# One product per expert tile in float32r instead of bf16, in a Mamba-2 and mixture-of-experts kernel

## The diff under test

The selection matrix sel is float32r instead of bf16. The three bf16 parts of b3 are copied once, at the end of the split, to a float32r tile, and this tile is the moving operand of the b3 product. Values, shapes and the place of the product are the same. In the same diff the loops of the issue order over pairs 3 to 5 (0 to 6 for SyncE) are written out as plain calls, and the setup instructions are put into functions; the instructions of each engine and their order stay as they were, but for the new copy.

```diff
-        sel = sb("sel", [BR, NTILES], BF16)
+        sel = sb("sel", [BR, NTILES], F32R)
+        b3_row = sb("b3_row", [BR, D], F32R)
         b3_parts = sb("b3_parts", [BR, D], BF16)
...
                     link(nc.vector.tensor_copy(b3_parts[:, :], b3_left))
+                nc.vector.tensor_copy(b3_row[:, :], b3_parts[:, :])
...
                 nc.tensor.matmul(FX[:, TR:TR + 2 * D], sel[:, t:t + 1].to_broadcast([BR, P]),
-                                 b3_parts[:, :].unsqueeze(1).to_broadcast([BR, 2, D]), start=True, stop=False)
+                                 b3_row[:, :].unsqueeze(1).to_broadcast([BR, 2, D]), start=True, stop=False)
...
-            for i in range(3, 6):
-                if is_pair(i):
-                    turn_y(i, 1)
-                if is_tile(PT * i - 21):
-                    expert_turn(PT * i - 21)
-                if is_pair(i):
-                    inter(i, 2)
...
+            turn_y(3, 1)
+            expert_turn(3)
+            inter(3, 2)
...
```

More of the change, by code:

```diff
@@ L327, in _ @@
-            sp_.wait_ge(gates_out, 16)
+            store_gates()
             load_gates(0)
             load_x(2)
[L330 to L335, removed]
@@ new lines, in _ @@
+            load_b3()
+            store_dump()
+            load_gates(1)
+            store_x1(0)
+            reload_x(3)
+            load_gates(2)
+            store_x1(1)
+            reload_x(4)
+            load_gates(3)
+            store_x1(2)
+            load_rows(0)
+            load_weights(0)
+            reload_x(5)
+            load_rows(1)
+            load_weights(1)
+            load_rows(2)
+            load_gates(4)
+            load_rows(3)
+            load_rows(4)
+            load_weights(2)
@@ new lines, in _ @@
+            load_rows(5)
+            load_weights(3)
+            load_weights(4)
+            load_rows(6)
+            load_weights(5)
+            load_weights(6)
+            load_rows(7)
+            load_weights(7)
+            store_x1(3)
+            load_rows(8)
+            load_weights(8)
+            reload_x(6)
+            load_rows(9)
+            load_weights(9)
+            load_rows(10)
+            load_gates(5)
+            load_rows(11)
+            load_rows(12)
+            load_weights(10)
@@ new lines, in _ @@
+            load_rows(13)
+            load_weights(11)
+            load_weights(12)
+            load_rows(14)
+            load_weights(13)
+            load_weights(14)
+            load_rows(15)
+            load_weights(15)
+            store_x1(4)
+            load_rows(16)
+            load_weights(16)
+            reload_x(7)
+            load_rows(17)
+            load_weights(17)
+            load_rows(18)
+            load_gates(6)
+            load_rows(19)
+            load_rows(20)
@@ new lines, in _ @@
+            load_weights(18)
+            load_rows(21)
+            load_weights(19)
+            load_weights(20)
+            load_rows(22)
+            load_weights(21)
+            load_weights(22)
+            load_rows(23)
+            load_weights(23)
+            store_x1(5)
+            load_rows(24)
+            load_weights(24)
+            load_rows(25)
+            load_weights(25)
+            load_rows(26)
+            load_gates(7)
+            load_rows(27)
+            load_rows(28)
@@ new lines, in _ @@
+            scatter(1, 7)
+            power_norm1(5)
+            weight_by_dt(3, 2)
+            weight_by_decay(3, 2)
+            add_out(0)
+            scatter(2, 0)
+            weight_by_dt(3, 3)
+            scatter(2, 1)
+            add_out(1)
+            scatter(2, 2)
+            scatter(2, 3)
+            add_out(2)
+            second_weight(2)
+            scatter(2, 4)
+            add_out(3)
+            power_y(3)
+            scatter(2, 5)
+            add_out(4)
+            scatter(2, 6)
@@ new lines, in _ @@
+            power_norm2(3)
+            weight_by_dt(4, 0)
+            weight_by_decay(4, 0)
+            add_out(5)
+            weight_by_dt(4, 1)
+            weight_by_decay(4, 1)
+            scatter(2, 7)
+            add_out(6)
+            power_norm1(6)
+            weight_by_dt(4, 2)
+            weight_by_decay(4, 2)
+            add_out(7)
+            add_out(8)
+            scatter(3, 0)
+            weight_by_dt(4, 3)
+            scatter(3, 1)
+            add_out(9)
+            scatter(3, 2)
@@ new lines, in _ @@
+            scatter(3, 3)
+            add_out(10)
+            second_weight(3)
+            scatter(3, 4)
+            add_out(11)
+            power_y(4)
+            scatter(3, 5)
+            add_out(12)
+            scatter(3, 6)
+            power_norm2(4)
+            weight_by_dt(5, 0)
+            weight_by_decay(5, 0)
+            add_out(13)
+            weight_by_dt(5, 1)
+            weight_by_decay(5, 1)
+            scatter(3, 7)
+            add_out(14)
+            power_norm1(7)
@@ new lines, in _ @@
+            weight_by_dt(5, 2)
+            weight_by_decay(5, 2)
+            add_out(15)
+            add_out(16)
+            scatter(4, 0)
+            weight_by_dt(5, 3)
+            scatter(4, 1)
+            add_out(17)
+            scatter(4, 2)
+            scatter(4, 3)
+            add_out(18)
+            second_weight(4)
+            scatter(4, 4)
+            add_out(19)
+            power_y(5)
+            scatter(4, 5)
+            add_out(20)
+            scatter(4, 6)
+            power_norm2(5)
@@ new lines, in _ @@
+            decay_exp(3, 0)
+            decay_exp(3, 1)
+            masked_da(3, 3)
+            decay_exp(3, 2)
+            decay_exp(3, 3)
+            decay_exp(3, 4)
+            decay_exp(3, 5)
+            take_tokens(3, 0)
+            edge_exp(3)
+            decay_exp(3, 6)
+            decay_exp(3, 7)
+            weight_by_d(3, 0)
+            normalise2(2)
+            take_tokens(3, 1)
+            expert_input(0)
+            take_tokens(3, 2)
+            take_tokens(3, 3)
+            modulate2(2)
@@ new lines, in _ @@
+            conv_first(4, 0)
+            conv_first(4, 1)
+            weight_by_d(3, 1)
+            expert_silu(0)
+            take_yt(3, 0)
+            softplus_exp(4)
+            expert_input(1)
+            squares(3, 0)
+            load_payload(2)
+            second_tanh(2)
+            weight_by_d(3, 2)
+            expert_silu(1)
+            conv_first(4, 2)
+            expert_input(2)
+            conv_silu(4, 0)
+            conv_first(4, 3)
+            weight_by_d(3, 3)
+            expert_input(3)
@@ new lines, in _ @@
+            squares(3, 1)
+            normalise1(5)
+            expert_silu(2)
+            conv_first(4, 4)
+            conv_silu(4, 1)
+            expert_input(4)
+            take_yt(3, 1)
+            conv_first(4, 5)
+            z_silu(4, 0)
+            expert_silu(3)
+            take_yt(3, 2)
+            squares(3, 2)
+            masked_da(4, 0)
+            expert_input(5)
+            masked_da(4, 1)
+            conv_first(4, 6)
+            conv_silu(4, 2)
+            expert_silu(4)
@@ new lines, in _ @@
+            conv_first(4, 7)
+            squares(3, 3)
+            z_silu(4, 1)
+            take_yt(3, 3)
+            z_silu(4, 2)
+            masked_da(4, 2)
+            z_silu(4, 3)
+            expert_silu(5)
+            conv_silu(4, 3)
+            modulate1(5)
+            expert_input(6)
+            decay_exp(4, 0)
+            decay_exp(4, 1)
+            masked_da(4, 3)
+            decay_exp(4, 2)
+            decay_exp(4, 3)
+            decay_exp(4, 4)
+            expert_input(7)
@@ new lines, in _ @@
+            decay_exp(4, 5)
+            take_tokens(4, 0)
+            edge_exp(4)
+            decay_exp(4, 6)
+            decay_exp(4, 7)
+            weight_by_d(4, 0)
+            expert_silu(6)
+            normalise2(3)
+            take_tokens(4, 1)
+            expert_input(8)
+            take_tokens(4, 2)
+            take_tokens(4, 3)
+            expert_silu(7)
+            modulate2(3)
+            conv_first(5, 0)
+            conv_first(5, 1)
+            weight_by_d(4, 1)
+            expert_silu(8)
@@ new lines, in _ @@
+            take_yt(4, 0)
+            softplus_exp(5)
+            expert_input(9)
+            squares(4, 0)
+            load_payload(3)
+            second_tanh(3)
+            weight_by_d(4, 2)
+            expert_silu(9)
+            conv_first(5, 2)
+            expert_input(10)
+            conv_silu(5, 0)
+            conv_first(5, 3)
+            weight_by_d(4, 3)
+            expert_input(11)
+            squares(4, 1)
+            normalise1(6)
+            expert_silu(10)
+            conv_first(5, 4)
@@ new lines, in _ @@
+            conv_silu(5, 1)
+            expert_input(12)
+            take_yt(4, 1)
+            conv_first(5, 5)
+            z_silu(5, 0)
+            expert_silu(11)
+            take_yt(4, 2)
+            squares(4, 2)
+            masked_da(5, 0)
```

(473 more changed lines are left out.)

516 lines of the change are left out of this document (54 added, 462 removed).

## What the kernel has to compute

```python
x = L0_attn_X                                   # (16, 512, 128)
h = _layernorm(x) * (1 + ca) + sa
x = x + ga * mamba2(h, ...)
h = _layernorm(x) * (1 + cb) + sb
x = x + gb * moe(h, ...)

def _moe(x, Wg, W1, b1, W2, b2, W3, b3):        # E = 8 experts, 2 per token, DFF = 256
    topv, topi = top_k(xt @ Wg.T, 2); w = softmax(topv)
    g = einsum('th,efh->etf', xt, W1) + b1
    v = einsum('th,efh->etf', xt, W2) + b2
    h = silu(g) * v
    eo = einsum('etf,ehf->eth', h, W3) + b3[:, None, :]
    return einsum('eth,te->th', eo, comb)
```

## The kernel as it stood

| | |
|---|---|
| time, median of 3 runs | 802.67 us (801.14, 802.67, 806.32) |
| profiled execution, span | 805.4 us |
| instructions | 13738 |
| TensorE matmul busy | 672.0 us (83%) |
| TensorE weight load busy | 513.4 us (64%) |
| VectorE busy | 559.1 us (69%) |
| ScalarE busy | 515.6 us (64%) |
| GpSimd busy | 465.1 us (58%) |
| mean granted TensorE clock | 0.936 |

### One profiled run, no edit

How to read it: one execution, slowest core, us unless ns; L and a number is a source line. 1 busy time by engine, 2 the same in 40 slices (tenths; PEclk the granted TensorE clock), 3 DMA queues, 4 the chain that set the end, 5 groups by cost and what they waited for, 6 DMA issues and landing times. The chain is left out here.

```text
span 805.4 us, 13738 instructions
## 1 busy us (share of the span) xinstructions
PE 672.0 (83%) x3713; PEld 513.4 (64%) x3713; DVE 559.1 (69%) x1642; ACT 515.6 (64%) x1223; POOL 465.1 (58%) x366
## 2 busy tenths in 40 slices
PE   3778798699879999999999999999986946577773
PEld 2447466467657776877787778778875735456552
DVE  3848949887997998799789968987873363142331
ACT  3896886986787898689969986797623211222220
POOL 2012032327164377766875876688787677476765
PEclk9889999888979999999999999999998688799997
DMA  4020001112023464465446543755565677778863
GB/s 146 16 60 1 1 27 33 53 40 81 7 73 110 108 194 97 114 161 149 105 106 179 112 100 81 193 136 129 129 160 129 147 183 160 188 164 193 176 144 27
DMA packets 81275, 88.86 MB, mean 110 GB/s; under 512 B 7360, under 2 KB 67696, under 8 KB 81200
## 3 DMA queue, kind: packets, MB, share of 16 engines
q1 hardware_dynamic: 54528, 61.37, 26.4%
q0 software_dynamic: 26672, 26.62, 18.6%
HBM read 54.50 MB, written 33.46 MB: 109 GB/s over the span
## 5 line engine op out<-in xcount | busy, mean ns | idle before, releaser
L544 POOL DMA_INDIRECT out<-xs x142 | 227.3, 1600 | 102.9 <-issue 52.0
L514 POOL DMA_INDIRECT rows<-payload,pos x128 | 132.7, 1036 | 77.9 <-DVE pos L1662 38.9
L1470 DVE SCALAR_TENSOR_TENSOR xbc<-T,table,xbc 128x511 f32<-128x511 f32 (+2 forms) x192 | 142.4, 746 | 10.9 <-ACT xbc L833 6.4
L1721 DVE SCALAR_TENSOR_TENSOR hid<-FV,wt,sg 128x256 f32<-128x256 f32 x142 | 61.9, 478 | 62.4 <-ACT sg L882 38.2
L889 ACT ACTIVATE xt<-FX 128x256 f32<-128x256 f32 x71 | 27.1, 381 | 100.9 <-PE FX L2298 88.1
L882 ACT ACTIVATE sg<-FG,wt 128x256 f32<-128x256 f32 x142 | 59.4, 472 | 48.6 <-PE FG L2308 44.6
L2151 PE MATMUL T<-h,win 128*128 128x512 f32 x128 | 73.9, 670 | 17.1 <-DVE xbc L1470 11.9
L2321 PE MATMUL FX<-wt,hid 128*128 128x128 f32 x568 | 85.0, 294 | 1.5 <-DVE hid L1721 1.1
L2308 PE MATMUL FG<-xt,wt 128*128 128x256 f32 x284 | 78.4, 401 | 8.6 <-DMA wt<-in_wt 4.4
L1729 DVE SCALAR_TENSOR_TENSOR xs<-FX,xs 128x128 f32<-128x128 f32 x142 | 43.0, 345 | 58.9 <-PE FX L2321 50.9
L472 POOL TENSOR_TENSOR rstd<-var,table 128x8 f32<-128x8 f32 x16 | 28.7, 1793 | 93.1 <-DVE var L1416 86.0
(11 more groups left out here) (210 smaller groups left out, 1341.3 us busy)
## 6 DMA issues: line engine op xcount, KB each, us to landing
wt<-in_wt SPq DMA_DIRECT2D x71, 386.0 KB
xs<-rows SPq DMA_DIRECT2D x71, 258.0 KB
x<-in_x SPq DMA_DIRECT2D x8, 512.0 KB
out<-x SPq DMA_DIRECT2D x8, 512.0 KB
out<-xs POOLq DMA_INDIRECT x142
rows<-pad SPq DMA_DIRECT2D x8, 258.0 KB
rows<-payload,pos POOLq DMA_INDIRECT x128
gate_a<-gates SPq DMA_DIRECT2D x8, 128.0 KB, 3.7
```

Source lines behind the costliest of these rows:

```text
L514: pool.indirect_dma_start(d["rows"], bass.IndirectOffsetOnAxis(ap=pos[:, k, n:n + 1], axis=0), payload[:, n, :], None).then_inc(scattered, 16)
L544: pool.indirect_dma_start(d["out"], bass.IndirectOffsetOnAxis(ap=xs[:, t % XSR, c, PAY - 1:PAY].bitcast(U32), axis=0), xs[:, t % XSR, c, 0 ...
L1470: last = nc.vector.scalar_tensor_tensor(out=xbc[:, t, k, tap:L], in0=T[:, k, 0:L - tap], scalar=w, in1=xbc[:, t, k, tap:L], op0=ALU.mult, ...
L1721: last = nc.vector.scalar_tensor_tensor(out=hid[:, t % 2, f, :], in0=FV[:, f * TR:(f + 1) * TR], scalar=wt[:, t % WR, B12 + FT + f:B12 + F ...
```

## A guess before measuring

TensorE was taken as the bound between 300 and 450 us, not after 600. Saving 0.1 us in 35 to 45 tiles (3.5 to 4.5 us), and little in the last 30, gave 799.0 us, range 791.5 to 807.0.

## On the chip

New time over old: 1.0046, so close to no change.

The kernel became slightly slower: 806.36 us at the median of 20 runs (800.91 to 810.6) against 802.67 us of 20 runs before (799.34 to 809.36), a ratio of 1.0046 with a 95% interval of 1.0025 to 1.0066. In time that is 3.7 us, between 2.0 and 5.3.

The account below looks back on a forecast made before the run.

Parts of the forecast that it names:

- what the 0.1 us gaps beside the product are: At the b3 product: some 0.1 us per tile at the switch between bf16 and float32 goes away.
- The evidence that misled: Rank step: its float32r products show no gap in front of the float32 ones, 505.45 to 505.56, 0.11 us.
- the pace of the stream: b3 product: float32r streams at most at one float32 record's pace, leaving the 0.21 us to the next product.
- how much of it counts, and where: 0.1 us less in 35 to 45 tiles where TensorE binds, 3.5 to 4.5 us; last 30 tiles at best 1.
- The named way to the slower side: b3 product: 256 columns at two float32 records' pace, 0.43 us, load unhidden; 811 us; chance 0.12 for slower by over 1%.

## Looking back

### Why the prediction of a small gain was wrong

The forecast was 799.0 us, with 3.5 to 4.5 us gained; 3.7 us were lost. The measured 806.36 us lay inside the range of 791.5 to 807.0 us and within 1%, but the sign was wrong.

**The main cause.** The b3 product is the one that adds the bias b3, over 32 rows, once in each of 71 expert tiles. As float32r it holds TensorE for 0.10 us longer, because its weight load is recorded with 0.18 us instead of 0.09 and nothing hides that load: between products over 128 rows, the load of the 32-row product starts only with its own matmul. In the tile worked near 424 us that is 0.20 us behind the start of the last of the turns (the transposes in front of it), where the load of a 128-row product starts along with that turn. Over 71 products the 0.10 us make 7.1 us of TensorE time, and the kernel was 3.7 us (2.0 to 5.3) slower. What shows it: with the product spread over 128 rows, so that the load hides, it takes TensorE the same time in both types to 0.01 us, where it was 0.10 us more in float32r; the float32r kernel then took 802.17 us against 804.44 of the kernel before the change, ratio 0.9951, and the bf16 one 802.35 us against 805.74, ratio 0.9953.

**The step that failed: what the 0.1 us gaps beside the product are.** The prediction saw 0.22 us in front of the b3 product (0.20 by the single records) where 0.11 was due, took that for the cost of a switch between bf16 and float32, and counted it as saved. It isn't one. In the kernel after, where all operands are four bytes wide, eight turns that begin at 418.94 are still followed by the b3 product only at 419.90, the same 0.96 us as in bf16 (0.97). The gap comes from the shape: with 128 rows, in bf16 and beside the same float32 products, it is 0.87 us, and the passage from the turns to the W3 products shrank from 1.18 to 0.98 us. The evidence that misled, a float32r product of the rank step (the one that gives each token its place among the rows of its expert) followed by a float32 one without a gap, had 128 rows on both sides.

**What the shape costs.** In the first 37 tiles the 32-row bf16 product costs 0.30 us more than the 128-row one, at the median from the start of the product in front to the second W3 record, in three parts of about 0.1 us: a gap in front of it, its own passage (0.21 us to the W3 products instead of 0.11, of which the exposed load is some 0.01 and the rest a gap behind it), and the exposed load of the first W3 product. In float32r it is 0.38 us: about the same three parts, and some 0.10 us more of its own load. The prediction had looked for only the first of them. The Trainium skill, page "TensorEngine Tiling (Array Packing)", section "Key Properties", says that changing the tiling mode drains TensorE; the gaps on both sides agree. That the 32-row form is such a mode is inferred from them.

**A step that held in part: the pace of the stream.** The prediction allowed float32r the pace of a float32 record, 0.21 us, and expected the distance to the next product to stay at 0.21. It became 0.31 us, yet not because of the stream: repeating the 32-row float32r product took about 0.115 us each, repeating the bf16 one 0.11. The difference is in the load. In a row of repeated products the second load starts 0.015 us behind the first in bf16 and 0.108 us behind it in float32r. The Trainium skill, page "TensorE: Matmul & The Clock Gate", section "Weight-path perf modes — Fast Weight Load (FWL) and DoubleRow", says that fast weight load is on when there are 128 weights and the input isn't FP32; the loads of 0.09 us in bf16, 0.18 us in float32r and 0.19 us in float32 agree, with float32r on the slow side.

**A step that was mis-sized: how much of it counts, and where.** The prediction counted the full difference in 35 to 45 tiles of the stretch shared with attention and little in the last 30. With the float32r product issued three times in the first 37 tiles (12.2 us more of TensorE) the kernel was 5.2 us slower, and in the last 34 tiles alone (11.6 us more) 4.4 us slower. So some 0.4 us per us count in either stretch (about 0.2 to 0.7 by the intervals). In the first, TensorE busy for 317.73 of 326.15 us still had idle time to fill; in the second, the product sits between the release of its accumulator FX and the W3 products, and in the last tile, where that chain sets the end, it went from 0.28 to 0.38 us. By these shares the change is worth 0.43 x 3.7 + 0.38 x 3.4 = 2.9 us, inside the measured 2.0 to 5.3.

**The named way to the slower side** was a stream at half the pace and a load that isn't hidden, 0.2 us in 45 tiles for 811 us. Its second half was what happened; the first didn't, and so the loss was smaller.

**What was ruled out.** The type itself has no further price: the bf16 product issued four times in each tile, 23.4 us more of TensorE, made the kernel 11.4 us slower, 0.49 us per us. Nor does float32r work lower the granted clock: with the float32r product issued three times in the last 34 tiles that stretch kept its 0.86 and was 5.7 us longer, and over all runs the mean clock was 0.928 against 0.924.

**What stays open.** The exact size of the loss: time falls by about 3.6 us for each 0.01 of granted clock (an estimate, a straight line fitted to the runs of all these kernels), and of the kernel before the clock in those 20 runs is on record only for the profiled one, 0.936, against 0.925 at the mean of the kernel after. 50 later runs of the kernel before, at a mean of 0.925, took 805 us at the mean; against them the kernel after is an estimated 1.5 us slower at equal clock (about 0 to 3), though they weren't measured together, so the 3.7 us may hold some difference of clock. The shares vary as well: the bf16 product issued twice, 7.8 us more of TensorE, cost 0.4 us (1.8 faster to 2.7 slower), an estimated 2.5 us at equal clock, and the 128 rows in bf16, some 21 us less of TensorE, gained only 3.8 us (1.0 to 6.6), 0.18 us per us, or an estimated 5.9 us at equal clock. Why time taken away seems to count for less than time added isn't shown.

### What to carry to other kernels

A gap beside a small product should be tied to one property before it is counted as saved: compare products that share the type but not the row count, and see whether the weight load starts ahead of its matmul or with it. Where a load starts with its matmul, part of it is paid: here 0.01 us in bf16 and 0.10 us in float32r or float32, so there the narrower type wins. Padding the contraction to the row count of the neighbours, with zeros, took away the gaps on both sides and hid the load of the product and that of its successor, 0.30 us in a tile, and gained 3.8 us here. And an engine that is 97% busy over a stretch passed on about 0.4 us of each microsecond added to it.

### What the runs showed of the hardware beyond that

A float32r product of 256 columns streams in about 0.115 us at the full clock, as a bf16 one does (0.11 us), where a float32 product needs two records. The load of 128 weights depends on the type and hardly on the rows, by the weight-load records of the bf16 product over 128 rows:

```profile
L2315 PEld LDWEIGHTS FX<-b_parts,sel x71: 95/98/181, 273.4 to 790.1; 128*128 128x128 bf16 x71
```

That is 0.098 us with 128 rows and 0.091 with 32. The Trainium skill, page "TensorE: Matmul & The Clock Gate", section "LDWEIGHTS (loading the stationary operand)", says that a 32x128 load takes as long as a 128x128 one; the two medians agree within 8%.
